# Causal attention with short rows two pairs ahead, another order of copies and exponentials, and row sums stored as 128-byte rows

### What is the reference?

```python
def _L2_attn_ref(x, w_kv_down, w_kv_up, w_q, w_out):
    latent_kv = x @ w_kv_down
    kv = latent_kv @ w_kv_up
    k, v = (kv[..., :HD], kv[..., HD:])
    ...
    att = jnp.einsum('bqhd,bkhd->bhqk', q, k) * scale
    causal = jnp.tril(jnp.ones((Tx, Tx), dtype=bool))
    att = jnp.where(causal, att, -jnp.inf)
    att = jax.nn.softmax(att, axis=-1)
    y = jnp.einsum('bhqk,bkhd->bqhd', att, v)
    y = y.reshape(Bx, Tx, HD)
    return y @ w_out
```

### What does the change do?

Short scores, their maxima and their exponentials are made for pair n + 2 instead of n + 1 in iteration n, in two buffers that alternate. ScalarE copies both turns of the long row first, then does the first short exponential, the copy of the short turn and the second short exponential; the projection copy comes ahead of the last long exponential. The emptying of the two output banks is split: ScalarE takes the short rows' bank, VectorE the long rows' bank, each with its own semaphore. The inverted sums are padded to 32 columns, transposed on VectorE in 32x32 blocks, and stored by four transfers whose rows are 32 floats long; before, one transfer stored single floats. The row of sums read back uses a part of an existing tile.

```diff
@@ -1610,21 +1610,24 @@
     pre = "ca"
     sb = lambda n, s, d=F32: ctx.enter_context(nc.sbuf_tensor(pre + n, s, d))
     sem = lambda n: nc.alloc_semaphore(pre + n)
-    w, late = W.qkv, R.xc[:].rearrange("p c t -> p (c t)")[:, 0:T]
+    w = W.qkv
+    xc = R.xc[:].rearrange("p c t -> p (c t)")
+    late, rrow = xc[:, 0:T], xc[:, T:2 * T]
     q, k = sb("q", [128, 2, B, T]), sb("k", [128, 2, B, T])
     v = sb("v", [128, 2, B, 8, C])
-    p = [sb("p_short", [128, 2, CW]), sb("p_long", [128, 2, T])]
+    p_short, p_long = sb("p_short", [128, 2, 2, CW]), sb("p_long", [128, 2, T])
     pT = [sb("pT_short", [128, 2, 4, 128]), sb("pT_long", [128, 2, 8, 128])]
     nm = sb("nm", [128, 4])
     rs = sb("rs", [128, B, 8, 2])
-    rinv = sb("rinv", [128, B, 8, 2])
-    rrow = sb("rrow", [128, T])
+    rinv = sb("rinv", [128, B, 32])
+    rturn = sb("rturn", [128, B, 32])
     r_dram = nc.dram_tensor(pre + "r_dram", [B, 16, 128], F32, kind="Internal").ap()
-    r_out, r_in = sem("r_out"), sem("r_in")
+    r_out, r_in, inverted = sem("r_out"), sem("r_in"), sem("inverted")
     w_loaded = [sem("w_loaded0"), sem("w_loaded1")]
     s_full, max_done, exp_done = sem("s_full"), sem("max_done"), sem("exp_done")
     t_full, t_a, t_d = sem("t_full"), sem("t_a"), sem("t_d")
-    pv_done, pv_out, inv_done, y_done = sem("pv_done"), sem("pv_out"), sem("inv_done"), sem("y_done")
+    pv_done, inv_done, y_done = sem("pv_done"), sem("inv_done"), sem("y_done")
+    pv_out = [sem("pv_out0"), sem("pv_out1")]
     W.y_done = y_done
     STEPS = HEADS // 2
     PIECES = 12
@@ -1677,8 +1680,12 @@
     def moved(g):
         return g // 2 + 1
 
+
     def scores_of(n, long):
-        return 2 * (2 * n + long)
+        return 2 * (min(2 * n + 2, 2 * PAIRS - 1) if long else max(2 * n - 1, 0))
+
+    def probabilities(n, long):
+        return p_long if long else p_short[:, n % 2]
 
     def last_turn(n, long):
         return number[long_turns(n, 1)[-1] if long else short_turns(n)[-1]]
@@ -1694,9 +1701,9 @@
         def spread(m):
             b = m % B
             sp.wait_ge(inv_done, m + 1)
-            sp.dma_start(r_dram[b].rearrange("a q -> q a"), rinv[:, b].rearrange("p t h -> p (t h)"),
-                         allow_slow_non_contiguous=True).then_inc(r_out, 16)
-            sp.wait_ge(r_out, 16 * (m + 1))
+            for i in range(4):
+                sp.dma_start(r_dram[b][:, 32 * i:32 * i + 32], rturn[32 * i:32 * i + 16, b]).then_inc(r_out, 16)
+            sp.wait_ge(r_out, 64 * (m + 1))
             if m:
                 sp.wait_ge(y_done, 2 * m)
             for hh in range(2):
@@ -1761,6 +1768,8 @@
             score_part(n, 0, 0, 1, (row_tile(n, 0) + 1) * 128)
 
         def long_score_first(n):
+            if n:
+                pe.wait_ge(max_done, scores_of(n - 1, 1) + 2)
             score_part(n, 1, 0, 0, CW)
 
         def long_score_rest(n):
@@ -1774,7 +1783,7 @@
             blocks = [(hh, s) for hh in heads for s in range(row_tile(n, long) + 1)]
             for i, (hh, s) in enumerate(blocks):
                 for bank, rows in zip(banks, HALVES):
-                    last = pe.transpose(R.ps[:, bank, i * PH:(i + 1) * PH], p[long][rows, hh, s * 128:(s + 1) * 128],
+                    last = pe.transpose(R.ps[:, bank, i * PH:(i + 1) * PH], probabilities(n, long)[rows, hh, s * 128:(s + 1) * 128],
                                         R.ident[rows, rows])
                     if i + 1 == len(blocks):
                         last.then_inc(t_full, 1)
@@ -1786,7 +1795,7 @@
             if not long and n % PER_STEP == 0:
                 settled(number["project", hp, PIECES - 1])
             if j == 0 and n >= PER_BATCH:
-                pe.wait_ge(pv_out, 2 * (n // PER_BATCH) - 1 + long)
+                pe.wait_ge(pv_out[long], n // PER_BATCH)
             for s in range(tb + 1):
                 for hh in range(2):
                     last = pe.matmul(R.ps[PH * hh:PH * hh + PH, 6 + tb // 4, (tb % 4) * 128:(tb % 4 + 1) * 128],
@@ -1797,23 +1806,20 @@
         for m in range(PIECES):
             project(0, m)
         short_score(0)
-        long_score_first(0)
-        long_score_rest(0)
-        turn(short_turns(0))
-        for x in pieces(0):
-            project(*x)
-        product(0, 0)
-        for n in range(PAIRS):
-            if n + 1 < PAIRS:
-                short_score(n + 1)
-            turn(long_turns(n, 0))
+        for n in range(-1, PAIRS):
+            if n + 2 < PAIRS:
+                short_score(n + 2)
+            if n >= 0:
+                turn(long_turns(n, 0))
             if n + 1 < PAIRS:
                 long_score_first(n + 1)
-            turn(long_turns(n, 1))
+            if n >= 0:
+                turn(long_turns(n, 1))
             if n + 1 < PAIRS:
                 long_score_rest(n + 1)
                 turn(short_turns(n + 1))
-            product(n, 1)
+            if n >= 0:
+                product(n, 1)
             if n + 1 < PAIRS:
                 for x in pieces(n + 1):
                     project(*x)
@@ -1848,38 +1854,35 @@
             tb = row_tile(n, long)
             a = scores_of(n, long) + hh
             act.wait_ge(max_done, a + 1)
-            row = p[long][:, hh, 0:(tb + 1) * 128]
+            row = probabilities(n, long)[:, hh, 0:(tb + 1) * 128]
             act.activation(row, row, ACT.Exp, bias=nm[:, a % 4:a % 4 + 1], scale=-1.0, accum_out=rs[:, b, tb, hh:hh + 1]).then_inc(exp_done, 1)
 
-        def take(n):
+        def take_short(n):
             hp, b, _j = place(n)
-            act.wait_ge(pv_done, 2 * n + 2)
-            for th in range(2):
-                act.activation(y[:, hp, b, th * CW:(th + 1) * CW], R.ps[:, 6 + th, :], ACT.Copy).then_inc(pv_out, 1)
+            act.wait_ge(pv_done, 2 * n + 1)
+            act.activation(y[:, hp, b, 0:CW], R.ps[:, 6, :], ACT.Copy).then_inc(pv_out[0], 1)
 
         for m in range(0, PIECES, 2):
             move(("project", 0, m))
         exponential(0, 0, 0)
         exponential(0, 0, 1)
-        move(short_turns(0)[0])
-        exponential(0, 1, 0)
-        move(("project", *pieces(0)[0]))
-        exponential(0, 1, 1)
-        for n in range(PAIRS):
-            move(long_turns(n, 0)[0])
-            if n + 1 < PAIRS:
-                exponential(n + 1, 0, 0)
-                exponential(n + 1, 0, 1)
-            move(long_turns(n, 1)[0])
+        for n in range(-1, PAIRS):
+            if n >= 0:
+                move(long_turns(n, 0)[0])
+                move(long_turns(n, 1)[0])
+            if n + 2 < PAIRS:
+                exponential(n + 2, 0, 0)
             if n + 1 < PAIRS:
                 move(short_turns(n + 1)[0])
+            if n + 2 < PAIRS:
+                exponential(n + 2, 0, 1)
+            if n >= 0 and ends_batch(n):
+                take_short(n)
+            if n + 1 < PAIRS:
                 exponential(n + 1, 1, 0)
-            if ends_batch(n):
-                take(n)
-            if n + 1 < PAIRS:
-                exponential(n + 1, 1, 1)
                 for x in pieces(n + 1)[0:1]:
                     move(("project", *x))
+                exponential(n + 1, 1, 1)
 
     def on_dve(dve):
         def move(what):
@@ -1903,38 +1906,47 @@
                 src = R.ps[:, 2 * hh:2 * hh + 2, :].rearrange("p a c -> p (a c)")[:, 0:cols]
             else:
                 src = R.ps[:, 2 * hh + 1, 0:cols]
-            dve.tensor_tensor_reduce(p[long][:, hh, 0:cols], src, late[:, T - cols:T], -1.0, LARGEST,
+            dve.tensor_tensor_reduce(probabilities(n, long)[:, hh, 0:cols], src, late[:, T - cols:T], -1.0, LARGEST,
                                      ALU.add, ALU.min, nm[:, a % 4:a % 4 + 1]).then_inc(max_done, 1)
 
         def invert(n):
             b = place(n)[1]
             dve.wait_ge(exp_done, scores_of(n, 1) + 2)
             if n >= 2 * PER_BATCH:
-                dve.wait_ge(r_out, 16 * (n // PER_BATCH - 1))
-            dve.reciprocal(rinv[:, b], rs[:, b]).then_inc(inv_done, 1)
-
+                dve.wait_ge(r_out, 64 * (n // PER_BATCH - 1))
+            dve.reciprocal(rinv[:, b, 0:16], rs[:, b].rearrange("p t h -> p (t h)")).then_inc(inverted, 1)
+            dve.wait_ge(inverted, n // PER_BATCH + 2)
+            dve.transpose(rturn[:, b], rinv[:, b]).then_inc(inv_done, 1)
+
+        def take_long(n):
+            hp, b, _j = place(n)
+            dve.wait_ge(pv_done, 2 * n + 2)
+            dve.tensor_copy(y[:, hp, b, CW:T], R.ps[:, 7, :]).then_inc(pv_out[1], 1)
+
+        dve.memset(rinv[:], 1.0).then_inc(inverted, 1)
         dve.wait_ge(W.late_loaded, 17)
         for m in range(1, PIECES, 2):
             move(("project", 0, m))
         maximum(0, 0, 0)
         maximum(0, 0, 1)
-        maximum(0, 1, 0)
-        move(short_turns(0)[1])
-        maximum(0, 1, 1)
-        move(("project", *pieces(0)[1]))
-        for n in range(PAIRS):
-            if n + 1 < PAIRS:
-                maximum(n + 1, 0, 0)
-            move(long_turns(n, 0)[1])
```

(21 more changed lines are left out.)

### What does the profiler show before the change?

How to read it: one execution, slowest core, us unless ns; L and a number is a source line. 1 busy time by engine, 2 the same in 40 slices (tenths; PEclk the granted TensorE clock), 3 DMA queues, 4 the chain that set the end, 5 groups by cost and what they waited for, 6 DMA issues and landing times. The chain is left out here.

```text
span 2140.8 us, 43376 instructions
## 1 busy us (share of the span) xinstructions
PE 1976.6 (92%) x17202; PEld 867.0 (41%) x17202; DVE 1562.8 (73%) x2221; ACT 1401.6 (65%) x2777; POOL 208.7 (10%) x388
## 2 busy tenths in 40 slices
PE   7999999999999899999989988889888889999998
PEld 4222222222223422222235666666665344444453
DVE  7999999999994699999566655556565455555553
ACT  4999999999996479989856666666665322222253
POOL 3011111101112411111000000000000200000000
PEclk7999999999999889999999999999999999999999
DMA  3010100101000110110100011111111145455510
GB/s 98 2 27 16 30 23 21 25 22 29 18 15 20 30 31 14 36 31 20 29 2 15 15 25 19 18 26 15 21 17 17 26 116 120 116 119 125 124 48 20
DMA packets 107017, 82.63 MB, mean 39 GB/s; under 512 B 54720, under 2 KB 89536, under 8 KB 102864
## 3 DMA queue, kind: packets, MB, share of 16 engines
q1 hardware_dynamic: 105872, 79.05, 16.0%
q10 hardware_dynamic: 432, 0.56, 0.1%
q0 software_dynamic: 528, 0.43, 0.1%
HBM read 62.98 MB, written 2.42 MB: 31 GB/s over the span
## 5 line engine op out<-in xcount | busy, mean ns | idle before, releaser
L1069 DVE TENSOR_REDUCE a0nm<-ps 128x2 f32<-128x1024 f32 x512 | 586.9, 1216 | 10.4 <-PE ps L936 8.2
L1047 ACT ACTIVATE a0p<-ps 128x512 f32<-128x512 f32 x1024 | 544.2, 599 | 60.2 <-PE ps L956 43.4
L970 PE MATMUL ps<-a0p,a0vst 128*32 128x256 f32 x4096 | 327.9, 392 | 27.4 <-ACT a0p L1047 14.0
L1069 DVE TENSOR_REDUCE a1nm<-ps 128x2 f32<-128x1024 f32 x256 | 294.7, 1217 | 6.9 <-PE ps L936 6.0
L1047 ACT ACTIVATE a1p<-ps 128x512 f32<-128x512 f32 x512 | 275.6, 596 | 34.2 <-PE ps L956 25.3
L956 PE MATMUL ps<-a0qm,a0k 32*128 32x512 bf16 x1024 | 277.0, 386 | 0.0
L2145 ACT ACTIVATE ex_s<-ps 128x512 f32<-128x512 f32 x128 | 76.5, 597 | 252.9 <-PE ps L2100 252.9
L936 PE MATMUL ps<-a0k,a0q 32*128 32x512 bf16 x1024 | 203.0, 394 | 18.0 <-DVE a0nm L1069 15.9
L2234 DVE TENSOR_TENSOR ex_su<-ex_s,ps 128x512 f32<-128x512 f32 x128 | 88.1, 688 | 115.2 <-PE ps L2104 114.7
L1750 PE MATMUL ps<-cak,caq 64*128 64x512 f32 (+3 forms) x768 | 172.2, 524 | 0.0
L970 PE MATMUL ps<-a1p,a1vst 128*32 128x256 f32 x2048 | 163.9, 392 | 6.4 <-ACT a1p L1047 5.5
(11 more groups left out here) (324 smaller groups left out, 2511.6 us busy)
## 6 DMA issues: line engine op xcount, KB each, us to landing
ex_wb<-ex_w_dram SPq DMA_DIRECT2D x62, 512.0 KB, 6.2
carrow<-car_dram SPq DMA_DIRECT2D x32, 256.0 KB, 4.4
xc_res<-a0rec SPq DMA_DIRECT2D x15, 256.0 KB
a0q<-a0parts_sb SPq DMA_DIRECT2D x95, 32.0 KB, 2.0
a1q<-a1parts_sb SPq DMA_DIRECT2D x94, 32.0 KB
a0k<-a0parts_sb SPq DMA_DIRECT2D x90, 32.0 KB, 2.0
a1k<-a1parts_sb SPq DMA_DIRECT2D x84, 32.0 KB
f2wg<-in_ex_gate SPq DMA_DIRECT2D x32, 64.0 KB, 1.8
```

The source lines that it names most:

```text
L970: last = pe.matmul(R.ps[32 * j:32 * j + 32, 6, cols], vst[:, g, s, j * HG // 4, :], p[:, s % 2, j, cols], start=(g == 0 and s == 0 and hal ...
L1047: act.activation(p[:, s % 2, e, :], R.ps[:, score_bank(n), :], ACT.Exp).then_inc(exp_done, 1)
L1069: dve.tensor_reduce(nm[:, u % 2, tb, 2 - 2 * z:4 - 2 * z, hf], R.ps[:, bank:bank + 2, :], X_AXIS, ALU.max, negate=True).then_inc(bank_free, 1)
```

### How fast was the old version?

| what | value |
|---|---|
| time, median of 3 runs | 2143.79 us (2137.61 to 2145.15) |
| profiled execution | 2142.62 us, span of its trace 2140.8 us |
| mean granted TensorE clock | 0.974 of full speed |
| TensorE matmuls busy | 1976.6 us, 92% of the span |
| VectorE busy | 1562.8 us, 73% |
| ScalarE busy | 1401.6 us, 65% |
| GpSimd busy | 208.7 us, 10% |

### Did it help?

The kernel now needs 3.1% less time.

The changed kernel takes 2076.28 us (2075.70 to 2076.46, 4 runs) against 2144.47 us (2137.61 to 2146.93, 4 runs) of the kernel before beside it: ratio 0.9687, 95% interval 0.9664 to 0.9709. It is faster by 68 us; the forecast was 2102 us with a range down to 2078 us. The span of its trace is 2074.4 us against 2140.8 us. In two later sessions of measurement the kernel before took 2130.38 us (2125.16 to 2132.32) and 2135.07 us (2125.39 to 2136.21); the changed kernel, measured again in the last of them alone, took 2076.87 us (2075.54 to 2078.03). Experiments 1 to 4 belong to the session with 2130.38 us; where one of them is compared with the changed kernel's 2076.87 us, that time is of the other session.

A forecast was written before the change was run, and what follows sets the result against it. The prediction took TensorE as the causal stage's bound, though not a full one, and summed 2143.8 - 37 (waits in the loop) - 5 (store at the stage's end) = 2102 us, range 2078 to 2129.

The forecast's parts named there:

- TensorE is the bound with gaps that others cause: Causal stage: TensorE busy 53.18 of 60 us, about 11% of its time waiting; VectorE and ScalarE have room.
- The order of copies, exponentials and short rows: Causal stage's loop: moved copies and exponentials, earlier short rows and split bank emptying cut TensorE's waits by 37 us.
- The wait row from which the 37 us were taken: Loop from 1250 us: transposes wait 28.4 us for ScalarE's copies of the long row's earlier turn.
- three quarters of 37.8 us: Share of waits counted as saved, since two banks still hand over; applied to 49 us for the whole loop: 37 us.
- the store's term: End of the causal stage: 128-byte rows remove the wait for the scaled output and slow products, 5 us.
- The forecast slower ending: Long rows' exponentials come too late, each of 64 pairs waits 0.4 us more: 2169 us; chance of slower 0.04.

The follow-up runs named there:

- Experiments 1 to 4: Kernel before with new store alone, 2109.29 us; kernel after with old store, 2103.19, with unread single-float store added, 2101.45, with both short exponentials between long copies, 2083.88.

### Why was the prediction right in direction and too small?

The kernel became 68 us faster by two parts of similar size: the new order of copies, exponentials and short rows, and the new store of the inverted row sums. Each put alone into the kernel before, in one session, the order brought 2130.4 to 2103.2 us and the store 2130.4 to 2109.3 us.

The main cause of what the prediction missed is the old store: written as single floats, it cost some 30 us inside the loop in the trace that the prediction read. With the new store alone, the span fell from 2140.8 to 2106.9 us, and the time from the issue of the first store to the loop's end from 488.77 to 458.87 us.

- That TensorE is the bound with gaps that others cause, and that VectorE and ScalarE have room, was right: after the change TensorE is busy 58.53 us in a stretch of 60 us, where it was busy 53.18 us, and VectorE and ScalarE did the same work in less time without becoming the limit.
- The order of copies, exponentials and short rows was forecast at 37 us. Alone, with the old store, it gave 27 us (2130.4 to 2103.2 us); on top of the new store about 32 us (2109.3 to 2076.9 us, across two sessions). Direction and mechanism hold. The idle time ahead of the long row's transposes fell from 13.1 to 1.0 us and ahead of the short row's from 19.8 to 10.6 us, as argued. ScalarE's two long copies side by side are 7 us of it: with the exponentials put back between them the kernel took 2083.9 us. The joint emptying of the two output banks was two waits of 1.8 us, and none of them is left.
- The wait row from which the 37 us were taken was misread. It held 28.4 us of waits for ScalarE's copies, in 31 waits of at most 3.2 us. With only the store changed it read 14.9 us with a longest wait of 0.7 us. So nearly half of it was no matter of ScalarE's order: in the longest waits ScalarE itself waited for TensorE's signal, which in the gap at 1230 us came 3.05 us after the transposes' modelled end. With the new store in place the order took about 17 us of the waits in these rows (14.9 to 7.4 us for the copies of the long row, 9.4 us to nothing for the projection copies), where the forecast counted on three quarters of 37.8 us, that is 28 us. That 37 us for the whole loop still lies near what the order gave is in part luck.
- The step that failed is the size of the store's term: 5 us, counted only where the last batch's result is waited for. That end did give about 5 us (a wait of 3.29 us and the slow products behind it are gone). The other 15 stores were taken as free, because nothing in the loop waits for their data. But while they drain TensorE's signals come up to 3.1 us late, and the low clock in the loop, most of it behind these stalls, lasts 30.7 us; with the new store alone the largest lag is 0.026 us and the low clock 3.4 us. In all the store's term measured 21 us in times of one session and 34 us by the spans of two traces. With 15 single-float stores added to the changed kernel whose data nothing reads, the time rose from 2076.9 to 2101.5 us.
- Store (34 us by span) and order (32 us by span, 2106.9 to 2074.4 us) make the 66 us by span; the prediction had 5 and 37. Counted the other way round, the order comes first with 38 us (2140.8 to 2102.7 us) and the store with 28 us (2102.7 to 2074.4 us). The forecast slower ending, long rows' exponentials that come too late, did not happen: ahead of the long row's transposes only 1.0 us of idle is left.

The Trainium skill, page DMA: Bandwidth & Descriptors, section Rules for kernel authors, says that a last dimension that isn't contiguous becomes one descriptor (one separate move) per element. The trace agrees: 30,976 packets fewer, which is 16 stores of 2,064 packets replaced by 16 times 128. The Trainium skill, page Perfetto Trace Analysis, section DMA Instruction — HWDGE (DVE, Sync), says that the completion signal of such a transfer waits until its write is completed and that "This can cause a surprisingly long delay especially when the write target is HBM"; here the packets of one old store went out within 2 us and it landed 10.7 us after its issue, against 2.7 to 4.2 us for the new form.

What stays open is where the signals are held. The records give a matmul's start and a modelled end, so in the gaps ahead of the short row's transposes they can't tell a TensorE that stood still from one whose signals came late. With the single-float stores added to the changed kernel TensorE itself stood still twice (4.27 and 1.66 us) inside groups of matmuls that wait for nothing, the first time right behind a 16 KB packet of a queue marked as instruction that took 3.90 us; in the traces without single-float stores no such packet of the loop took over 1.45 us. So late instructions are a rival to late signals; which of the two makes the other gaps was not tested. The Trainium skill, page Perfetto Trace Analysis, section Per-engine timelines, says that TensorE's end times are estimates and that a signal's way lies outside the recorded window; the trace agrees, with a signal 3.05 us behind a modelled end. Nor was it shown why the stalls are long after a step's first batch and short or absent after its second. Of the order's gain, some 7 us are no gaps in the records. And the two parts alone sum to 48 us (21 and 27 us in one session), while both together gave 58 us in another; the kernel before itself varied by 7 us within the one and 11 us within the other, so the two may add up or help each other.

### What carries over to other kernels?

A transfer that nothing waits for may still cost the engines time: a store of 2,048 single floats cost between 1.3 and 2.1 us each of its 16 times (21 to 34 us in all). In a wait row, look at the longest wait beside the total; waits that end together on several engines at the moment a DMA lands, with a releaser that belongs to no running stage, point to that DMA. With the long stalls went most of the low clock too (30.7 us of it in the loop, 3.4 us with the new store alone), so a stall's price can be more than its length.

### What was not expected of the hardware?

Semaphore signals of matmuls that normally rise 0.014 us after the modelled end rose up to 3.08 us late while a store of 2,048 single floats to DRAM drained; with 128-byte rows, 64 transfers of 2 KB in all, the largest lag was 0.026 us. The kernel with the old store varied from 2125 to 2147 us between sessions and launches; with the new one from 2075.5 to 2078.0 us.
